# Expert chunks of batches 0 to 2 placed in the last chain of a decoder layer

### Which function is being tuned?

```python
def decoder(x, ...):
    x = _layernorm(x + _L0_attn_ref(x, ...))       # 16 heads of 128, weights = codes * repeat(scales, 32)
    x = _layernorm(x + _L0_xattn_ref(x, fside, ctx))  # one int8 "smooth quant" expert per batch
    x = _layernorm(x + _L0_ffn_ref(x, ...))
    return x

def _L0_ffn_ref(x, gate_w, W, atoms, expert_atom_weights, importance, mask_idx):
    logits = jnp.clip(xt @ gate_w.T, -50.0, 50.0)
    top_w, top_idx = jax.lax.top_k(logits, 2)
    rw = jax.nn.softmax(top_w, axis=-1)
    deltas = jax.nn.softmax(expert_atom_weights, axis=-1) @ atoms
    weighted = deltas * jax.nn.sigmoid(importance)         # 8 experts x 2048 entries of a sparse matrix
    vals = jnp.einsum('tk,tks->ts', rw, weighted[top_idx])
    contrib = jax.ops.segment_sum((xt[:, mask_idx % H] * vals).T, mask_idx // H, num_segments=H)
    return xt @ W.T + contrib.T
```

### What was edited?

The chunks of batches 0, 1 and 2 all go between the pieces of batch 3's chain, each batch with its own x2, its transposed parts and its routing weights (in memory that is free by then). Two chunks of a tile are scaled by ScalarE and summed by GpSimd, the other two are mixed by VectorE straight from the bank into x2. The pieces of a chain stand mostly two slots apart. From group 8 on, a weight group is made one step earlier (for groups up to 31) and lowered at the head of the step after. The first three groups take their scales from a small load that TensorE spreads over the partitions. Four blocks of small matmuls (atoms, same) are spread over four slots each.

```diff
-    return FIRST - 1 if c < 3 else max(c - 5, -1) if c < 32 else c if c < 44 else c + 4
+    return FIRST - 1 if c < 3 else max(c - 5, -1) if c < 8 else c - 6 if c < 32 else c if c < 44 else c + 4
+def low_step(c):
+    return prep_step(c) + (c >= 8)
...
-CHAIN_AT = [190, 260, 330, 393]
+CHAIN_AT = [190, 263, 336, 393]
...
-ROWS, ROWMAX, ROUND_AT, CLIP = 11, 13, 14, 16
+ROWS, ROWMAX, ROUND_AT, CLIP = 14, 16, 18, 20
...
-X2T, X2HI, X2LO, GATE, READ, ROUTE, PLACES, ROUTE_EXP, SHARES = 71, 73, 74, 77, 79, 80, 81, 81, 83
+X2T, X2HI, X2LO, GATE, READ, ROUTE, PLACES, ROUTE_EXP, SHARES = 79, 81, 82, 84, 86, 88, 89, 90, 91
...
-FFN_AT = [[CHAIN_AT[g] + 84 + 3 * f for f in range(FS)] for g in range(2)] + [
-    [CHAIN_AT[3] + t for t in (24, 27, 33, 34, 35, 46, 47, 60)], [CHAIN_AT[3] + GATE + 1] * FS]
+FFN_AT = [[CHAIN_AT[3] + t for t in ts] for ts in (
+    (-3, -2, -1, 1, 2, 3, 6, 10), (15, 16, 17, 21, 23, 28, 31, 35), (39, 41, 43, 45, 55, 57, 63, 70),
+    (GATE + 1,) * FS)]
...
 def f_bank(g, f):
-    return last_banks[f] if g == B - 1 else spare_banks[f % 4] if g == 2 else link_ps[:, :]
+    return last_banks[f] if g == B - 1 else spare_banks[f % CHUNKS]
...
 def chunk(g, f):
-    if g < 2 and f:
-        pe.wait_ge(f_scaled, FS * g + f)
+    if g or j:
+        before = HALF * (TB * g + j - 1) + c % HALF + 1
+        pe.wait_ge(f_scaled if c < HALF else f_mixed, before)
...
+def add_chunks(g, j):                                                   # GpSimd
+    pool.wait_ge(f_scaled, HALF * (TB * g + j + 1))
+    then(pool.tensor_tensor(acc[j][:, :], acc[j][:, :], part[j][:, :], ALU.add))
+    pool.tensor_tensor(acc[j][:, 0:D], acc[j][:, 0:D], acc[j][:, D:2 * D], ALU.add).then_inc(sum_made, 1)
...
+def mix_chunk(g, f):                                                    # VectorE
+    j, c = f // CHUNKS, f % CHUNKS
+    dve.wait_ge(f_made, FS * g + f + 1)
+    for e in range(2):
+        ins = dve.scalar_tensor_tensor(x2[g][:, j, 0:D], f_bank(g, f)[:, e * D:(e + 1) * D],
+                                       weight[g][:, j, 2 * c + e:2 * c + e + 1], x2[g][:, j, 0:D],
+                                       ALU.mult, ALU.add)
...
 def load_group(eng, c):
+    if c < STAGES:
+        eng.dma_start(block_rows[:, k, :].rearrange("b (k f) -> b k f", k=2), rows).then_inc(blocks_in, 16)
-    for b in range(4):
+    for b in range(4) if c >= STAGES else []:
         eng.dma_start(scal[k][b * BLK:(b + 1) * BLK, :]...)
...
+for c in range(STAGES):                                                 # TensorE
+    pe.matmul(first_banks[c], blocks, block_rows[:, c, :], start=True, stop=True).then_inc(spread_first, 1)
```

More of the change, by code:

```diff
@@ L98 @@
-MM2, DEQ2, ADD2, STATS2, RSTD2, NORM2 = 59, 61, 62, 64, 65, 68
-X2T, X2HI, X2LO, GATE, READ, ROUTE, PLACES, ROUTE_EXP, SHARES = 71, 73, 74, 77, 79, 80, 81, 81, 83
-GU_NEXT, DW_NEXT = 38, 44
+X1T, AMAX, SMOOTH, UNSMOOTH, SW, SX = 0, 2, 4, 6, 6, 8
+ROWS, ROWMAX, ROUND_AT, CLIP = 14, 16, 18, 20
+ROWS_W, ROWMAX_W, ROUND_W, CLIP_W = 20, 22, 24, 26
+QTURN, QT, QTURN_W, QT_W, SPREAD, SPREAD_READ = 26, 28, 30, 32, 34, 36
+MM1, DEQ1, TANH, ACTIVE, AMAX2, SMOOTH2, UNSMOOTH2, SDW, SA = 38, 40, 42, 44, 46, 48, 50, 50, 52
@@ L101 @@
+ROWS2, ROWMAX2, ROUND2, CLIP2 = 54, 56, 58, 60
+QTURN2, QT2, SPREAD2, SPREAD_READ2 = 62, 64, 66, 68
+MM2, DEQ2, ADD2, STATS2, RSTD2, NORM2 = 69, 71, 72, 74, 75, 77
+X2T, X2HI, X2LO, GATE, READ, ROUTE, PLACES, ROUTE_EXP, SHARES = 79, 81, 82, 84, 86, 88, 89, 90, 91
+GU_NEXT, DW_NEXT = 42, 52
 GU_FIRST, DW_FIRST = 120, 124
 XT_AT = {2: 168, 3: 183}
[L103 to L108 removed]
@@ L109 @@
-SCALE_AT = [[s + 2 for s in FFN_AT[g]] for g in range(3)] + [[CHAIN_AT[3] + 86 + 2 * f for f in range(FS)]]
-ADD_AT = [[s + 1 for s in SCALE_AT[g]] for g in range(B)]
-STATS3_AT = [CHAIN_AT[0] + 111, CHAIN_AT[1] + 111, CHAIN_AT[3] + 72, CHAIN_AT[3] + 111]
+END = CHAIN_AT[3] + 136
+HALF = CHUNKS // 2
+FFN_AT = [[CHAIN_AT[3] + t for t in ts] for ts in (
+    (-3, -2, -1, 1, 2, 3, 6, 10), (15, 16, 17, 21, 23, 28, 31, 35), (39, 41, 43, 45, 55, 57, 63, 70),
+    (GATE + 1,) * FS)]
+SCALE_AT = [[s + 3 for s in FFN_AT[g]] for g in range(3)] + [[CHAIN_AT[3] + SHARES + 1 + f for f in range(FS)]]
@@ L112 @@
+ADD_AT = [[s + 2 for s in SCALE_AT[g]] for g in range(B)]
+ADD_AT[2][1] = CHAIN_AT[3] + SDW + 1
+MIX_AT = [[s + 4 for s in FFN_AT[g]] for g in range(3)]
+MIX_AT[2][3] = CHAIN_AT[3] + UNSMOOTH2 + 1
+STATS3_AT = [CHAIN_AT[3] + t for t in (24, 48, 78, 108)]
 RSTD3, NORM3, STORE = 1, 4, 5
-IDX_TURN, MIX_TURN, ATOMS_MM, SAME_MM = 15, 20, 24, 33
+IDX_TURN, MIX_TURN, ATOMS_MM, SAME_MM = 15, 20, 24, 34
 ZERO_AT, FFN_IN = 12, 24
@@ L118 @@
 RAW_AT = 144
-WALL_AT = 151
+WALL_AT = 157
 def program(nc, a, out):
@@ L178, in program @@
         gap, share = sb("gap", [P, TB]), sb("share", [P, TB, 2])
-        weight, second = sb("weight", [P, TB, EXPERTS]), sb("second", [P, TB, EXPERTS])
+        weight = [sb(f"weight{g}", [P, TB, EXPERTS]) for g in range(B)]
+        second = sb("second", [P, TB, EXPERTS])
         slab_words = 2 * KT * (WIDE + D + EXPERTS) + 4096 + 2 * TB * EXPERTS
@@ L223, in program @@
         x2 = [tenant(0, f"x2_{k}", [P, TB, D + EXPERTS]) for k in range(2)]
-        x2t_hi, x2t_lo = tenant(0, "x2t_hi", [P, KT, S], F32R), tenant(0, "x2t_lo", [P, KT, S], F32R)
+        x2t_hi, x2t_lo = [tenant(0, "x2t_hi0", [P, KT, S], F32R)], [tenant(0, "x2t_lo0", [P, KT, S], F32R)]
         assert places[0] <= nc.sbuf_base
+        for tiles, name, k in ((x2t_hi, "x2t_hi1", 0), (x2t_lo, "x2t_lo1", 1)):
+            tiles.append(nc.alloc_sbuf_tensor_at(name, [P, KT, S], F32R, offset=xb_at + 4 * k * TB * D))
+        for g, slot in ((2, (LOADS - RING) % RING), (3, (LOADS - RING + 1) % RING)):
+            at = ring_at + slot * 4 * 4 * KT * 256
+            x2t_hi.append(nc.alloc_sbuf_tensor_at(f"x2t_hi{g}", [P, KT, S], F32R, offset=at))
+            x2t_lo.append(nc.alloc_sbuf_tensor_at(f"x2t_lo{g}", [P, KT, S], F32R, offset=at + 4 * KT * S))
+            x2.append(nc.alloc_sbuf_tensor_at(f"x2_{g}", [P, TB, D + EXPERTS], F32, offset=at + 8 * KT * S))
         w_rows = nc.alloc_sbuf_tensor_at("w_rows", [P, TB, D], F32, offset=upper_at)
@@ L306, in program @@
             sem(n) for n in ("gate_product", "gate_read", "gap_made", "gap_exp", "weights_made"))
-        f_made, f_scaled, f_taken, added, sum_made = (
-            sem(n) for n in ("f_made", "f_scaled", "f_taken", "added", "sum_made"))
+        f_made, f_scaled, f_mixed, f_taken, sum_made = (
+            sem(n) for n in ("f_made", "f_scaled", "f_mixed", "f_taken", "sum_made"))
         result_made, stored = sem("result_made"), [sem(f"stored{k}") for k in range(2)]
@@ L408, in _ @@
                             sp.wait_ge(result_made, g + 1 + (j if g == B - 1 else 0))
-                            sp.dma_start(out[g, j * P:(j + 1) * P, :], x2[g % 2][:, j, 0:D])\
+                            sp.dma_start(out[g, j * P:(j + 1) * P, :], x2[g][:, j, 0:D])\
                               .then_inc(stored[g % 2], 16)
@@ L426, in _ @@
                                base=0, pattern=[[-1, P]], channel_multiplier=1).then_inc(consts, 1)
+            pool.memset(blocks, 1.0).then_inc(blocks_made, 1)
+            pool.wait_ge(blocks_made, 1)
+            pool.affine_select(out=blocks, in_=blocks, compare_op=ALU.is_ge, fill=0.0, base=0,
+                               pattern=[[1, P]], channel_multiplier=-BLK).then_inc(blocks_made, 1)
+            pool.wait_ge(blocks_made, 2)
+            pool.affine_select(out=blocks, in_=blocks, compare_op=ALU.is_ge, fill=0.0, base=BLK - 1,
+                               pattern=[[-1, P]], channel_multiplier=BLK).then_inc(blocks_made, 1)
             pool.dma_start(imp_sb, a["L0_ffn_importance"]).then_inc(imp_in, 16)
@@ L581, in tail @@
                     for f in range(FS):
-                        if s == ADD_AT[g][f]:
-                            add_chunk(g, f)
+                        if f % CHUNKS == HALF - 1 and s == ADD_AT[g][f]:
+                            add_chunks(g, f // CHUNKS)
                     t = s - STATS3_AT[g]
@@ L592, in _ @@
             for n in range(FIRST, STEPS + 1):
+                for c in range(8, NG):
+                    if low_step(c) == n and lowered_by(c) == "pool":
+                        lower(c)
                 tail(PER * n)
@@ L607, in _ @@
                 for c in groups_at(n):
-                    if lowered_by(c) == "pool":
+                    if c < 8 and lowered_by(c) == "pool":
                         lower(c)
@@ L841, in turn_x2 @@
                         at = k * S + j * P
-                        last = pe.transpose(bank_x(g)[:, at:at + P], x2[g % 2][:, j, k * P:(k + 1) * P], ident[:, :])
+                        last = pe.transpose(bank_x(g)[:, at:at + P], x2[g][:, j, k * P:(k + 1) * P], ident[:, :])
                 last.then_inc(x2_turned, 1)
@@ L854, in route @@
                     for k in range(KT):
```

(136 more changed lines are left out.)

72 lines of the change are left out of this document (21 added, 51 removed).

### Where does the old version spend its time?

The page is one execution under the profiler, slowest core; times in us unless marked ns, Lnnn a source line. Parts: engine busy times, 40 slices in busy tenths (PEclk is TensorE's granted clock), DMA queues, the critical chain, the costliest instruction groups (busy, mean ns, idle before and its releaser), DMA issues.

```text
span 526.5 us, 9125 instructions
## 1 busy us (share of the span) xinstructions
PE 430.8 (82%) x3121; PEld 402.9 (77%) x3121; DVE 329.3 (63%) x762; ACT 302.4 (57%) x784; POOL 266.1 (51%) x341
## 2 busy tenths in 40 slices
PE   1679998889899979979979889897987886356665
PEld 1569997789898979969979878787987775255454
DVE  1366759777677657758778674587676537443335
ACT  2265444666676689658676655675664655344321
POOL 3173314787877667645445414483551545314324
PEclk9999889999999989989999999998998999968768
DMA  7538993443546651025433300124241000000000
GB/s 177 120 74 211 160 214 101 82 96 90 114 96 136 180 164 20 2 70 79 111 87 88 81 1 1 40 72 102 79 81 42 0 2 20 2 1 0 1 20 20
DMA packets 42093, 39.96 MB, mean 76 GB/s; under 512 B 7344, under 2 KB 40568, under 8 KB 41592
## 3 DMA queue, kind: packets, MB, share of 16 engines
q1 hardware_dynamic: 38736, 37.12, 30.1%
q0 software_dynamic: 2624, 1.72, 2.0%
q10 hardware_dynamic: 688, 0.55, 0.4%
HBM read 36.15 MB, written 3.22 MB: 75 GB/s over the span
## 4 chain that ended last, share of the span: by engine, by line
PE 48%; DVE 14%; POOL 13%; ACT 11%; issue 8%; DMA 4%; SPq 1%; ACTq 0%; POOLq 0%; DVEq 0%
PE qk_ps L621 3%; PE ptp L680 3%; POOL w_lo L454 3%; PE qk_ps L623 3%; PE qk_ps L622 3%; POOL prob L467 3%; ACT prob L1027 3%; PE out_ps L621 2%; PE link L621 2%; PE score L621 2%; PE out_ps L622 2%; PE score L623 2%; PE score L622 2%; PE out_ps L623 2%; PE o_ps L621 2%
## 5 line engine op out<-in xcount | busy, mean ns | idle before, releaser
L467 POOL TENSOR_SCALAR prob<-prob,rinv 128x256 f32<-128x256 f32 x128 | 78.9, 638 | 131.5 <-DVE rinv L1267 131.2
L454 POOL TENSOR_TENSOR w_lo<-code,w_hi 128x512 fp32r<-128x512 f32 x55 | 77.9, 1416 | 53.4 <-ACT w_hi L1006 53.1
L621 PE MATMUL qk_ps<-xt_hi,w_hi 128*128 128x256 f32 x256 | 80.7, 315 | 20.3 <-DVE qk_lo L1273 8.8
L1273 DVE SCALAR_TENSOR_TENSOR qk_lo<-qk_ps,bias,qk_hi 128x256 fp32r<-128x256 f32 x128 | 55.9, 478 | 50.5 <-ACT qk_hi L1037 50.2
L623 PE MATMUL qk_ps<-xt_hi,w_lo 128*128 128x256 f32 x256 | 74.5, 291 | 0.0
L622 PE MATMUL qk_ps<-xt_lo,w_hi 128*128 128x256 f32 x256 | 74.4, 291 | 0.0
L1045 ACT ACTIVATE o_hi<-o_ps,bias 128x256 fp32r<-128x256 f32 x64 | 30.6, 479 | 72.2 <-PE o_ps L623 72.2
L1037 ACT ACTIVATE qk_hi<-qk_ps,bias 128x256 fp32r<-128x256 f32 x128 | 54.1, 479 | 26.5 <-PE qk_ps L623 26.3
L621 PEld LDWEIGHTS qk_ps<-xt_hi,w_hi 128*128 128x128 f32 x256 | 50.7, 198 | 23.5 <-DVE qk_lo L1273 10.1
L1027 ACT ACTIVATE prob<-score,negmax 128x256 f32<-128x256 f32 x128 | 60.1, 481 | 6.3 <-DVE negmax L1285 6.3
L1285 DVE TENSOR_REDUCE negmax<-score 128x2 f32<-128x512 f32 x64 | 43.8, 685 | 22.0 <-PE score L623 21.7
(11 more groups left out here) (290 smaller groups left out, 1322.5 us busy)
## 6 DMA issues: line engine op xcount, KB each, us to landing
code<-in_L_attn_wq_codes SPq DMA_DIRECT2D x14, 256.0 KB, 2.5
scal<-in_L_attn_wq_scales SPq DMA_DIRECT2D x56, 64.0 KB, 3.6
code<-in_L_attn_wv_codes SPq DMA_DIRECT2D x14, 256.0 KB, 2.5
scal<-in_L_attn_wv_scales SPq DMA_DIRECT2D x56, 64.0 KB, 3.3
code<-in_L_attn_wo_codes SPq DMA_DIRECT2D x14, 256.0 KB, 2.7
scal<-in_L_attn_wo_scales SPq DMA_DIRECT2D x56, 64.0 KB, 2.4
code<-in_L_attn_wk_codes SPq DMA_DIRECT2D x13, 256.0 KB, 2.6
scal<-in_L_attn_wk_scales SPq DMA_DIRECT2D x52, 64.0 KB, 3.8
```

What stands on the lines that cost most here:

```text
L454: pool.tensor_tensor(weights(c, w_lo_sb), code[c % STAGES][:, :], weights(c, w_hi_sb).bitcast(F32), ALU.subtract).then_inc(w_lo["pool"], 1)
L467: pool.tensor_scalar(prob[n % 2][:, q, :], prob[n % 2][:, q, :], rinv[n % 2][:, q:q + 1], 1.0, ALU.mult, ALU.mult).then_inc(prob_made, 1)
L621: pe.matmul(dst, lh, rh, start=start, stop=False)
L1273: dve.scalar_tensor_tensor(qk_lo[n % 2][:, m, :], qk_ps[:, m, :], bias[:, at:at + 1], qk_hi[n % 2][:, m, :].bitcast(F32), ALU.add, ALU.sub ...
```

### How fast was the old version?

| | us |
|---|---|
| median of 3 runs | 533.23 |
| lowest and highest | 529.86, 534.01 |
| profiled execution, time | 528.22 |
| profiled execution, span | 526.5 |
| TensorE matmul busy | 430.8 (82%) |
| TensorE weight load busy (overlaps it) | 402.9 (77%) |
| VectorE busy | 329.3 (63%) |
| ScalarE busy | 302.4 (57%) |
| GpSimd busy | 266.1 (51%) |
| mean granted TensorE clock | 0.942 |

### Faster or slower?

New time over old: 0.896, so faster.

| | before | after |
|---|---|---|
| median, us | 533.62 | 477.87 |
| lowest and highest, us | 529.86, 535.82 | 473.94, 481.05 |
| ratio, 95% interval | | 0.896 (0.887 to 0.904) |
| profiled execution, time | 528.22 | 478.80 |
| profiled execution, span | 526.5 | 477.0 |

The medians are over all executions; the ratios leave out those more than 1.5% above the fastest of their kernel, since some kernels here have a few such slower ones.

What follows compares the result with a forecast made beforehand. The prediction took TensorE to set the time in the attention loop. From 533.2 us it took 28 for the loop and 3 for the start, and added 14 for the tail: 516 us, range 503 to 528.

Steps and rivals of the forecast that it cites:

- TensorE sets the time in the loop, and the chunks and their waits leave it: Attention loop: TensorE, busy 8 or 9 tenths in nearly every slice, sets the time; moving sixteen chunks out takes 36 us away.
- The chunks take 26 us of matmuls and 10 us of idle time in the loop, of which 28 will be gained: Attention loop: sixteen chunks at 1.63 us each, plus TensorE idle 5.2 and 4.9 us for ScalarE's scaling; 28 us gain counted.
- the cut to 28: Attention loop: of 36 us only 28 counted, as idle time partly returns with ScalarE and VectorE near their limit.
- The low weights a step later and the chain pieces two slots apart change little and count as nothing: Attention loop: these schedule changes, with the attention steps, were said to change little else; nothing counted for them.
- 3 us at the start: Start: the first three weight groups no longer bring scales in four broadcast transfers each, 0.43 us apiece; 3 us gain.
- The tail grows by 14 us: Behind the loop: sixteen chunks only partly fit 20 us free on TensorE, and mixing is shared; 14 us longer.
- The case against: Tail: clock stays lower, chunks cost 2.6 us each, VectorE's mixing delays the chain; 35 us growth, 537 us; slower outcome 0.05.

### Why the forecast had the direction and missed the size

The kernel became 56 us faster (533.6 to 477.9); the forecast was 17 us, 516, with 503 as the lower end. The main cause is the move of the sixteen chunks out of the attention loop, which saves 34 us if it is made first and 19 if it is made last; the new places of chains, weight groups and wall, counted as nothing, save 15 us on top of the move, and 30 without it. The rest, some 6 us, is the start, the shared mixing and the own buffers together. Of the 38 us between forecast and median the profiled loop makes 28 (it lost 56 us instead of 28: some 8 more than forecast in the steps with chunks, 20 in the others), the tail 4, and 6 lie between the difference of the medians and that of the two profiled executions.

- TensorE sets the time in the loop, and the chunks and their waits leave it: right. With the chunks put back alone the kernel took 497.0 us, 19 us more, and steps 57 to 63 55.3 us instead of 41.8.
- The chunks take 26 us of matmuls and 10 us of idle time in the loop, of which 28 will be gained: the 36 us were right as a sum, the cut to 28 wrong. With the chains, the weights and the wall at their old places, the steps 47 to 52 and 57 to 63 took 118.3 us with the chunks and 81.5 without, 36.8 us; some 23 of them are TensorE's busy time and 13 its idle time. The idle time didn't come back under another name: TensorE stood still 13.7 us in steps 57 to 63 with the chunks and 5.6 without. The reason given for the cut, that ScalarE and VectorE are near their limit in the same steps, was a misreading: in steps 47 to 51 and 57 to 63 of the kernel before, VectorE was busy 57 and 61% of the time and ScalarE 63 and 56%.
- The low weights a step later and the chain pieces two slots apart change little and count as nothing: the step that failed most, by 15 us together with the later read of the expert wall, which the forecast didn't name. The time lay in steps that it never looked at. With the weights made and lowered as before the kernel took 485.2 us, 7.3 more: GpSimd's scatter of the expert table (1.6 to 1.7 us to issue) stood ahead of the low weights (1.32 us), and TensorE waited for them four times, 6.2 us in all, where the changed kernel has no such wait; steps 10, 14, 18 and 22 were longer. With the chains at the old places alone it took 480.9 us, not to be told from 477.9; with the wall read at the old slot alone 476.9. All three together cost 14.9 us, more than their sum of 9 (each good to about 3 us). The traces show one reason: the next weight group's loads wait for the low weights and stand ahead of the wall's load in SyncE's queue, so late low weights make that load start 2 us later in the step, and only then does the early read stall for long (step 26 took 11.5 us with all three, 6.5 with the early read alone, 4.8 without it).
- 3 us at the start: the first step's low part started at 27.9 us instead of 31.1. But the seven kernels with the new start had it between 26.6 and 29.2 us, and the old start was profiled once, so the 3 us are right to within about 1.5. That the fewer scale loads are the cause is not shown: the new start was never undone alone.
- The tail grows by 14 us, since ScalarE, VectorE and GpSimd share the mixing: mis-sized. It grew by 10.3 us. The move made 6.0 at the old places (76.9 to 82.9) and 8.0 at the new (80.2 to 88.2), and the new places 3.3 and 5.3; with them the third chain reaches further into the tail, but one and the same tail also differed by 3.6 us between two kernels with the clock, so that this split is rough.
- The case against, that the tail's clock stays at the lower level and the tail grows by 35 us: it went the other way. The mean granted clock of the tail rose from 0.78 to 0.89, and its first 31 us had the full 2.4 GHz (granted clock 1.00). More work was part of what made room for itself.

The terms also don't add: the move and the new places save 49 us together, and 34 and 30 alone. Some 10 of the 15 us of overlap lie in steps 47 to 52 and 57 to 63 (the new places save 13.5 us there with the chunks and 2.9 without; in the profiled spans the overlap is 13.4). Both take away the same idle time: with the chunks in the loop, TensorE's waits for a read of their one bank were 10.0 us in steps 57 to 63 with the chains at the old places and 5.1 at the new, and without the chunks there are none. The loop's commonest step takes 4.75 us in every variant; the average step before was 6.6.

What stays open: how the 6 us of the mixing, the own buffers and the start divide, which distance among the chains' pieces matters most, and how much of the move's gain comes from the four banks in turn that the chunks have behind the loop; none was tried.

### What carries over to other kernels?

Before forecasting a change of schedule, list the length of every step of the loop and compare it with the commonest undisturbed one (here 4.75 us against a mean of 6.6). The longest steps are the ones to explain, and some are steps that the headline of the change doesn't name. The idle time measured ahead of the work that left counted in full here, where TensorE set the pace; before discounting it, look how busy the other engines are in those very steps. Two repairs that remove the same idle time don't add, so judge them by a square of runs, each with and without the other.

### What did the hardware show that was not expected?

The same tail of 300 matmuls, in the same order, took 88.0 us in the changed kernel at a mean granted clock of 0.89, and 84.4 us at 0.94 in the one that differs from it only in making and lowering the weights as before. Its line (from and to, length, then the busy us and instructions of TensorE's matmuls, its weight loads, VectorE, ScalarE and GpSimd, then the granted clock, the DMA share and GB/s):

```profile
397.00:481.40 84.40, 60.91 (x300) 48.41 (x298) 53.04 (x157) 30.86 (x74) 30.61 (x49) 0.94 0.04 13
```

TensorE was busy 60.9 us of it instead of 64.5, and idle 23.5 us in both, so the difference is the clock's: it moves a tail by nearly 4 us between kernels whose tails are alike, as much as several of the effects above. With the chunks back in the loop the tail's clock was 0.77 and 0.78, with them between the chain's pieces 0.88 to 0.94. In the changed kernel it fell as the queue thinned (TensorE busy 27.0 us of 31, 21.5 of 30, 16.0 of 27; same columns):

```profile
388.90:420.00 31.10, 27.00 (x145) 21.54 (x144) 23.43 (x60) 15.90 (x37) 14.29 (x24) 1.00 0.00 1
420.00:450.00 30.00, 21.52 (x94) 16.69 (x92) 17.61 (x54) 9.16 (x23) 8.23 (x11) 0.89 0.06 18
450.00:477.00 27.00, 15.96 (x64) 12.83 (x64) 12.02 (x44) 5.78 (x14) 8.04 (x14) 0.75 0.06 20
```

Matmuls of 128x512 followed one another by 0.43 us in the tail of the kernel before (487.8 to 489.9 us, granted clock 0.50) and by 0.23 us in the loop with the chunks put back (granted clock 1.00). The Trainium skill, "TensorE: Matmul & The Clock Gate", Part 1, puts the two levels at 1.2 and 2.4 GHz and says that the slow one is the default and that activity releases it; by that page such matmuls follow one another by 427 or 216 ns, and the traces agree to within 0.02 us.
